# Sparse selection on TensorE: key turns ahead of the older batch's weighted values

## The edit

In the loop on TensorE the turning of the next gathered batch's keys moves from behind the weighted values of the batch two back to ahead of them. Their waits move with them. Nothing changes on the other engines, and no instruction is added or left out.

```diff
                         i.then_inc(s_s, 1)
+                if after(n_):
+                    turn_keys(after(n_))
                 if 0 <= old < NBAT:
                     pe.wait_ge(s_pte, old + 1)
                     pe.wait_ge(s_oe, old)
...
                     i.then_inc(s_o, 1)
-                if after(n_):
-                    turn_keys(after(n_))
                 for pair in PAIRS_AT.get(n_, [])[1:]:
                     pe.wait_ge(s_qe, PAIR_NO[pair])
                     queries(pair, 6)
```

## What the kernel has to compute

```python
q = (x @ wq).reshape(B, S, H, hd)          # H = 16 heads of hd = 128
k = x @ wk
v = x @ wv
gather = jax.vmap(lambda kk, ii: kk[ii])
k_sel, v_sel = (gather(k, idx), gather(v, idx))      # 32 rows for each token
scores = jnp.einsum('bthd,btkd->bhtk', q, k_sel) * hd ** (-0.5)
scores = jnp.where(valid[:, None], scores, NEG)
p = jax.nn.softmax(scores, axis=-1)
o = jnp.einsum('bhtk,btkd->bthd', p, v_sel)
return o.reshape(B, S, H * hd) @ wo
```

## The kernel as it stood

| quantity | value |
| --- | --- |
| time, median of 3 | 2768.98 us |
| profiled execution, its own time | 2765.3 us |
| its span | 2763.5 us |
| granted TensorE clock, mean of the span | 0.957 |
| TensorE busy, whole span | 2404.2 us (87%) |
| VectorE busy | 1702.7 us (62%) |
| ScalarE busy | 1342.7 us (49%) |
| GpSimd busy | 1081.8 us (39%) |
| selection, 2050 to 2595 us: TensorE busy | 470.77 of 545 us |
| selection: GpSimd busy | 341.14 of 545 us |
| selection: granted clock | 0.98 |

### One profiled run, no edit

How to read it: one execution, slowest core, us unless ns; L and a number is a source line. 1 busy time by engine, 2 the same in 40 slices (tenths; PEclk the granted TensorE clock), 3 DMA queues, 4 the chain that set the end, 5 groups by cost and what they waited for, 6 DMA issues and landing times. The chain is left out here.

```text
span 2763.5 us, 45060 instructions
## 1 busy us (share of the span) xinstructions
PE 2404.2 (87%) x16007; PEld 1850.3 (67%) x16007; DVE 1702.7 (62%) x3437; ACT 1342.7 (49%) x2720; POOL 1081.8 (39%) x989
## 2 busy tenths in 40 slices
PE   4976899999998985979989889898878998887799
PEld 4864555555555544868877777677767877776688
DVE  7547764766747817554556988979835454545443
ACT  3433446445454453432239777768644443434232
POOL 2542112102102102542316655536346666767232
PEclk9987999999999995989999999999989999999999
DMA  5233000000000004242000000000033333323200
GB/s 167 78 108 90 15 13 21 19 17 16 12 9 19 2 2 136 79 136 84 12 14 1 1 8 1 1 8 1 8 123 93 87 96 92 102 85 100 91 9 23
DMA packets 77669, 136.60 MB, mean 49 GB/s; under 512 B 25872, under 2 KB 47336, under 8 KB 76560
## 3 DMA queue, kind: packets, MB, share of 16 engines
q0 software_dynamic: 26336, 73.01, 8.9%
q1 hardware_dynamic: 51120, 60.72, 6.9%
HBM read 112.48 MB, written 20.81 MB: 48 GB/s over the span
## 5 line engine op out<-in xcount | busy, mean ns | idle before, releaser
L1483 ACT ACTIVATE PT<-ps 128x512 f32<-128x512 f32 (+3 forms) x640 | 298.1, 537 | 335.6 <-PE ps L1240 335.3
L2371 POOL DMA_INDIRECT KV<-kv_scratch,sidx x384 | 364.7, 950 | 197.4 <-issue 129.7
L35 PE MATMUL ps<-KIh,qih 128*128 128x512 f32 (+2 forms) x640 | 248.0, 387 | 51.6 <-DVE Isc L1915 41.0
L1360 DVE TENSOR_REDUCE xn<-ps 128x1 f32<-128x512 f32 x384 | 241.2, 684 | 40.9 <-PE ps L1225 38.7
L1975 POOL TENSOR_TENSOR part_sum<-part_sum,rlp 128x1024 f32<-128x1024 f32 (+7 forms) x120 | 210.2, 1752 | 87.8 <-ACT rlp L1810 86.8
L1915 DVE SCALAR_TENSOR_TENSOR Isc<-ps,iw,Isc 128x1024 f32<-128x1024 f32 (+7 forms) x216 | 208.8, 966 | 52.9 <-ACT ps L1834 47.6
L36 PE MATMUL ps<-KIl,qih 128*128 128x512 f32 (+2 forms) x640 | 239.6, 374 | 0.0
L37 PE MATMUL ps<-KIh,qil 128*128 128x512 f32 (+2 forms) x640 | 239.1, 374 | 0.0
L1834 ACT ACTIVATE ps<-ps,iwa 128x1024 f32<-128x1024 f32 (+7 forms) x240 | 198.1, 857 | 48.0 <-PE ps L37 47.5
L2285 ACT ACTIVATE sP<-sP,snm 128x128 f32<-128x128 f32 (+2 forms) x256 | 110.4, 432 | 188.6 <-DVE snm L2356 188.6
L35 PEld LDWEIGHTS ps<-KIh,qih 128*128 128x128 f32 x640 | 124.3, 194 | 96.8 <-issue 75.5
(11 more groups left out here) (359 smaller groups left out, 6668.6 us busy)
## 6 DMA issues: line engine op xcount, KB each, us to landing
cs<-in_rope SPq DMA_DIRECT2D x20, 512.0 KB, 4.2
ycomb<-y_rows SPq DMA_DIRECT2D x16, 512.0 KB, 4.9
w1raw<-in_w SPq DMA_DIRECT2D x14, 512.0 KB, 6.7
KV<-kv_scratch,sidx POOLq DMA_INDIRECT x384
xn_rows<-xnr SPq DMA_DIRECT2D x8, 512.0 KB, 4.8
w2raw<-in_w SPq DMA_DIRECT2D x14, 256.0 KB, 7.0
wir<-in_wi SPq DMA_DIRECT2D x1, 2176.0 KB, 10.2
X<-in_x SPq DMA_DIRECT2D x1, 2048.0 KB, 8.3
```

Of the source, the lines that this page charges most:

```text
L35: pe.matmul(out, lhs[0], rhs[0], start=start, stop=False)
L1360: v.tensor_reduce(part, o, AX_X, ALU.max).then_inc(a_free, 1)
L1483: s.activation(PT[:, rnd % 2, hh, lo:CH], ps[:, BANK[kind, u, j, r, hh % 2], lo:CH], ACT.Exp, scale=SCALE).then_inc(a_exp, 1)
L2371: g.indirect_dma_start(KV[:, BG * (k % RB) + m, :], None, a["kv_scratch"], bass.IndirectOffsetOnAxis(sidx[:, t % 2, at:at + 1], 0)).then_i ...
```

## Timing with the edit

The kernel now needs 0.76% more time.

The changed kernel takes 2788.23 us (median of 10 runs, 2783.26 to 2794.90) against 2768.25 us for the kernel before (10 runs, 2759.15 to 2771.31). The ratio is 1.0076 with a 95% interval of 1.0063 to 1.0090: slower by 20 us (the difference of the medians), where 2 us had been forecast and 2763 to 2779 us had been given as the range. The profiled execution of after took 2789.12 us, its span is 2787.4 us, and its mean granted clock is 0.950 (before: 0.957). The two profiled executions lie 23.9 us apart in their spans; 2.5 us of that is there before the first key turn of the selection begins (2056.04 for 2053.57 us).

A forecast was written before the change was run, and what follows sets the result against it. The prediction took TensorE to bound the selection. Its terms, -6 + 7 + 4, gave +5 us at most; with part of the cost swallowed by later slack it said +2 us: 2771 us, range 2763 to 2779.

The forecast's parts named there:

- Saving, put at 6 us: Ahead of dense weighted values on TensorE: turns fill the wait for ScalarE's copy, about 31 iterations at 0.2 us each.
- Ready weighted values fall behind a turn that waits, 7 us: In gather-bound iterations on TensorE: 0.91 us of ready values falls behind the wait, lost once per run, about eight times.
- about eight runs of waits: In TensorE's gather-bound iterations: the loss of 0.9 us stays once per run, about eight times, 7 us.
- Adjoining batches, three places at about 1.5 us each, 4 us: Where two gathered batches adjoin: weighted values stand behind a waiting turn, so gathers reusing their buffer start later; 4 us cost.
- The way to the other side, 2760 us: Ahead of dense values: all 31 iterations save 0.4 us, gathers absorb the losses; chance of faster by over 0.2% 0.18.

## Looking back

### Why the prediction was wrong

The prediction had three terms: 6 us saved, 7 us lost once per run of gather-bound iterations, 4 us lost where gathered batches adjoin. With some of the cost swallowed by slack it gave 2771 us and a range of 2763 to 2779 us. The kernel took 2788.23 us, 20 us above the 2768.25 us of before.

The main cause of the measured outcome is seven turns of the loop in which the older batch (the one two back, whose weighted values are computed in that turn) is gathered, above all the two at each of three places where two gathered batches adjoin. With the key turns moved ahead in those seven alone, the kernel took 1.0062 times the kernel before (17 us more); with the other 39 moved and these left, it took 1.0009 times (2.5 us more). There a circle closes: the turn waits for a gather to land, the weighted values stand behind the turn, and GpSimd can't start the next gather before these values release the buffer. GpSimd's wait for gathered weighted values grew from 60.2 to 86.3 us, and TensorE's wait ahead of the turns from 24.1 to 44.2 us. With a fourth buffer for the gathered rows (in a kernel that leaves the low-order term of the tokens out of the queries to make room for it) the circle is open: the stretches at the three places are 91.9 us in the old order and 91.5 us in the new one, and the same change makes the kernel faster, from 2736.61 to 2725.81 us.

Point by point:

- *Saving, put at 6 us: the turns fill the wait for ScalarE's copy ahead of the dense weighted values.* Right in mechanism: the idle time ahead of these values fell from 7.8 us, 4.9 us of it for ScalarE, to 1.0 us over the stage. It was put too low: with four buffers, where no gather wait hides it, it is 10.8 us. Where TensorE waited for no gather, a step from one key turn to the next fell from 8.63 us (2259.56 to 2268.19 in the kernel before) to 8.06 us (2268.67 to 2276.73 in the changed one), though the listed wait in it had been 0.33 us. With three buffers the next turn then waited 1.61 us for its gather, where it had waited for none before.
- *Ready weighted values fall behind a turn that waits, 7 us.* The mechanism was seen: with only the dense turns moved, the wait for gathers was 36.8 us for 24.1. Against the saving it leaves 2.5 us (0 to 5.5), and the forecast had +1 us for these two terms. That the two sums lie so near is partly luck. If the saving is the 10.8 us of the four-buffer kernels, this cost is an estimated 13 us and not 7, so both terms were too low. The count of about eight runs of waits was off too: three of the eight in the trace are the adjoining places themselves, which had a term of their own.
- *Adjoining batches, three places at about 1.5 us each, 4 us.* This is the step that failed. The places were named rightly, but the stretches around them (from the key turn ahead of a place to the first one behind it) grew by 7.06, 5.84 and 5.53 us, 18.4 us for 4. The forecast had seen that the next gather would start some 4.5 us later, and that the gather after it would move back too, but it priced that at little more than the turns' own 1.09 us. It didn't follow the late gather to its own turn. That turn stands ahead of its weighted values too, waits 2.91 us at the second place, and makes GpSimd pause once more, 5.16 us. With only the turn of the second adjoining batch moved at each place, the kernel took 1.0023 times the time of before; with only the turn after it moved there (and one at the start of the list), 1.0007 times; with both, 1.0062 times. A delay that was reckoned once goes round twice.
- *The clock* was in no term of the forecast. At the three places the granted clock was 0.88, 0.88 and 0.92 for 0.95, 0.91 and 0.95 before, and TensorE was busy 35.21, 32.56 and 31.73 us for 32.24, 29.27 and 29.48. So about 8.5 of the 18.4 us is nearly the same work done more slowly, and the rest is idle time. The low clock comes behind longer idle stretches: near 2340 us 3.73 us idle, then 0.55. The Trainium skill, "TensorE: Matmul & The Clock Gate", Part 1, says that idle time halves the clock and activity releases it; this case's trace agrees, as the clock is 1.00 again once TensorE has worked from 2340.21 to 2344.00. That the clock was a consequence and not a cause of its own is shown by the four-buffer kernels: without gather waits the clock at the three places is 1.00 in either order, and the new order has the faster time.
- *The way to the other side, 2760 us, if all dense iterations save 0.4 us.* It did not happen with three buffers. With four, the saving was 10.8 us; if all of it belongs to the 39 turns whose older batch is dense, that is an estimated 0.28 us for each.

### What to carry to other kernels

When a consumer is moved behind another instruction that may wait, ask what it releases. If it frees the buffer of the very queue that the other instruction waits for, the two waits form a circle, and a delay must be followed around it until it dies out; one pass gave 4 us here and the chip 18.4 us. Such a reordering can be worth its while in nearly all turns of a loop and ruinous in a few: look at where the pattern of the loop is broken, and keep the old order there, or give the ring one more buffer before judging the order. A saving of this kind also counts only where the moved instruction's data have already come: with three buffers the next wait for a gather took it back.

### What the runs showed of the hardware

- A gather's wait outlasts its last issue. The last row set's issue ended at 2338.37 and the turn that needs it began at 2340.21, 1.84 us later; in the kernel before it was 1.83 us. The Trainium skill, "Perfetto Trace Analysis", section "DMA Instruction — SWDGE (GPSIMD)", says that the profiler's end of such an instruction is the end of writing descriptors and not of the transfer; the 1.84 us agree with that.
- GpSimd issues one row set per 1.25 us, 10 us for a gathered batch, and no faster when it is late (1.25 us a row set also behind the pause of 6.27 us). So what it loses can come back only where TensorE is behind by more, which is an argument and was not tested by itself.
- One more buffer is worth more than the order: 2736.61 us for 2766.3 us with the order of before (ratio 0.9886, some 31 us), though 24.1 us was all the wait for gathers that TensorE showed. 17.6 us of it is at the three places where two gathered batches adjoin: their stretches last 109.5 us with three buffers, at a granted clock of 0.95, 0.91 and 0.95, and 91.9 us with four, at 1.00. The rest was not taken apart. The kernel with the fourth buffer leaves out a term of the queries, so its time shows what a buffer is worth and is not that of a kernel to keep.
